# Second attention with one pair of score banks: VectorE's statistics between the reciprocals and the value sums

## The edit

The reciprocals of the denominators become a step of their own, `sums`, with the lag of two samples that they had. VectorE's order in a sample was maxima and subtraction, statistics, reciprocal, division; it becomes maxima and subtraction, reciprocal, statistics, division. No instruction is added or removed, and the other engines' programs are as before.

```diff
-        lags = dict(now=0, lag1=1, lag2=2, lag3=3)
+        lags = dict(now=0, lag1=1, sums=2, lag2=2, lag3=3)
...
+        src2 = m.ps[:, 6:8, :].rearrange("p a (j t) -> p (a j) t", t=P)
+
+        def sums(g, b, s):
+            eng.wait_ge(sum_ps.sem, sum_ps.at(g, s + 1))
+            eng.reciprocal(rec[:, :], src2[:, :, C]).then_inc(rec_sb.sem, 1)
+
         def lag2(g, b, s):
-            eng.wait_ge(sum_ps.sem, sum_ps.at(g, s + 1))
-            src = m.ps[:, 6:8, :].rearrange("p a (j t) -> p (a j) t", t=P)
-            eng.reciprocal(rec[:, :], src[:, :, C]).then_inc(rec_sb.sem, 1)
             eng.wait_ge(rec_sb.sem, rec_sb.at(g, s + 1))
             eng.wait_ge(add_sb.sem, add_sb.at(g, 3 * s - 2) if s else add_sb.at(g - 1, 3 * TS - 2))
-            eng.tensor_tensor(part[:, :, :], src[:, :, 0:C], bc(rec[:, :], [P, H, C]), ALU.mult).then_inc(part_sb.sem, 1)
+            eng.tensor_tensor(part[:, :, :], src2[:, :, 0:C], bc(rec[:, :], [P, H, C]), ALU.mult).then_inc(part_sb.sem, 1)
...
-        rounds(eng, ("now", "lag3", "lag2"), lambda g, b: None, after=after, until=TS + 2,
-               now=now, lag2=lag2, lag3=lag3)
+        rounds(eng, ("now", "sums", "lag3", "lag2"), lambda g, b: None, after=after, until=TS + 2,
+               now=now, sums=sums, lag2=lag2, lag3=lag3)
```

## What the kernel has to compute

```python
# h = h + _L1_attn_ref(_layernorm(h), WQ, WK, WV, Wout, bout)
q = (v @ WQ).reshape(B, S, H, C)          # H = 8 heads, C = 64
k = (v @ WK).reshape(B, S, H, C)
val = (v @ WV).reshape(B, S, H, C)
scores = jnp.einsum('bshc,bthc->bsth', q, k) * SCALE
A = jax.nn.softmax(scores, axis=2)        # over the 128 keys t
u = jnp.einsum('bsth,bthc->bshc', A, val).reshape(B, S, H * C)
return u @ Wout + bout
```

## Baseline

| what | before |
|---|---|
| time, median of 3 | 930.96 us (930.23 to 936.41) |
| the profiled execution's own time | 925.52 us |
| its span | 923.6 us |
| busy: TensorE matmul, VectorE, ScalarE, GpSimd | 859.3, 706.3, 634.7, 517.6 us |
| maxima, L2309, 64 times | 77.9 us, 1218 ns each |
| subtraction, L2312, 64 times | 78.3 us, 1224 ns each |
| value sums divided, L2320, 64 times | 44.2 us, 691 ns each |
| score matmuls, L2272, 256 of them | 72.9 us |

### Its profile

How to read it: one execution, slowest core, us unless ns; L and a number is a source line. 1 busy time by engine, 2 the same in 40 slices (tenths; PEclk the granted TensorE clock), 3 DMA queues, 4 the chain that set the end, 5 groups by cost and what they waited for, 6 DMA issues and landing times.

```text
span 923.6 us, 37147 instructions
## 1 busy us (share of the span) xinstructions
PE 859.3 (93%) x13496; PEld 643.5 (70%) x13496; DVE 706.3 (76%) x1984; ACT 634.7 (69%) x1216; POOL 517.6 (56%) x817
## 2 busy tenths in 40 slices
PE   7899987999799999999999988899999999989998
PEld 3355565777587888888888875566566656557887
DVE  6678656888665778888888877988888888985654
ACT  2455576888667777777877866677777777754544
POOL 0010116987683778888887866556565655553210
PEclk9999999999999999999999999999999999999999
DMA  7633000000000000000000000000000000000101
GB/s 161 185 70 102 1 1 2 1 0 1 1 1 2 3 4 2 0 0 0 0 0 0 1 2 2 1 3 1 0 0 0 0 0 0 1 2 14 28 23 31
DMA packets 10660, 14.90 MB, mean 16 GB/s; under 512 B 8864, under 2 KB 9120, under 8 KB 9760
## 3 DMA queue, kind: packets, MB, share of 16 engines
q1 hardware_dynamic: 10400, 13.39, 6.0%
q10 hardware_dynamic: 192, 0.59, 0.3%
HBM read 11.89 MB, written 2.10 MB: 15 GB/s over the span
## 4 chain that ended last, share of the span: by engine, by line
issue 23%; POOL 18%; PE 16%; DVE 8%; POOLq 2%; DVEq 1%; ACT 0%; ACTq 0%
POOL e_acc L1678 5%; PE ps L2506 4%; POOL a_sum L2210 4%; PE ps L2549 3%; POOL a_sum L2212 2%; PE ps L1752 2%; PE ps L1764 2%; DVE a_rmax L2309 2%; DVE a_diff L2312 2%; POOL a_sum L2214 2%; DVE e_part L1918 2%; PE ps L2272 1%; POOL h L2218 1%; POOL e_fold L1708 1%; PE ps L2539 1%
## 5 line engine op out<-in xcount | busy, mean ns | idle before, releaser
L1989 ACT ACTIVATE e_hid<-ps,cst 128x512 f32<-128x512 f32 x256 | 153.1, 694 | 12.0 <-PE ps L1752 11.1
L1678 POOL TENSOR_TENSOR e_acc<-e_acc,e_part 128x512 f32<-128x512 f32 x96 | 124.4, 1296 | 33.6 <-DVE e_part L1918 30.7
L1764 PEld LDWEIGHTS ps<-ew,e_hid 128*64 128x64 f32 x4096 | 126.1, 138 | 20.4 <-issue 10.1
L1764 PE MATMUL ps<-ew,e_hid 128*64 128x64 f32 x4096 | 136.4, 224 | 1.3 <-DVE e_part L1918 0.7
L1752 PE MATMUL ps<-e_xs,ew 64*128 64x256 f32 x1024 | 124.5, 388 | 0.0
L1918 DVE TENSOR_TENSOR e_part<-ps,e_wt 128x512 f32<-128x512 f32 x128 | 85.2, 684 | 34.4 <-PE ps L1764 31.0
L1752 PEld LDWEIGHTS ps<-e_xs,ew 64*128 64x128 f32 x1024 | 95.9, 189 | 12.8 <-ACT e_hid L1989 1.0
L2210 POOL TENSOR_TENSOR a_sum<-a_part 128x256 f32<-128x256 f32 x64 | 47.1, 736 | 79.4 <-DVE a_part L2320 79.4
L2272 PE MATMUL ps<-a_u,a_xs 64*128 64x512 f32 x256 | 72.9, 645 | 16.0 <-DVE a_diff L2312 13.5
L2365 ACT ACTIVATE a_ex<-a_diff 128x1024 f32<-128x1024 f32 x64 | 67.7, 1058 | 22.2 <-DVE a_diff L2312 22.2
L2309 DVE TENSOR_REDUCE a_rmax<-ps 128x8 f32<-128x1024 f32 x64 | 77.9, 1218 | 3.9 <-PE ps L2272 3.9
(11 more groups left out here) (288 smaller groups left out, 1960.7 us busy)
## 6 DMA issues: line engine op xcount, KB each, us to landing
x_in<-x_dram SPq DMA_DIRECT2D x12, 384.0 KB, 6.3
cst<-cst_dram SPq DMA_DIRECT2D x1, 3133.0 KB, 15.6
out_dram<-e_res SPq DMA_DIRECT2D x16, 128.0 KB, 2.0
ew<-ew_dram SPq DMA_DIRECT2D x1, 1024.0 KB, 8.5
x_in<-x_dram SPq DMA_DIRECT2D x5, 192.0 KB, 4.6
x_in<-x_dram ACTq DMA_DIRECT2D x3, 192.0 KB, 4.2
ew<-ew_dram SPq DMA_DIRECT2D x1, 512.0 KB, 9.3
cst<-cst_dram SPq DMA_DIRECT2D x1, 448.0 KB, 9.2
```

The source lines that it names most:

```text
L1678: eng.tensor_tensor(acc[:, :, :, :], acc[:, :, :, :], part[n % RING][:, :, :, :], ALU.add).then_inc(sum_sb.sem, 1)
L1764: mm = eng.matmul(m.ps[rows, 6 + n % 2, to:to + C], hid[e][:, a:a + C], w2[:, e * C:e * C + C], start=True, stop=True)
L1989: nc.scalar.activation(hid[e][:, :].rearrange("p (r t) -> p r t", r=2), m.ps[:, home(n):home(n) + 2, j * 256:(j + 1) * 256], ACT.Relu, bia ...
```

## On the chip

Faster: a run takes 1.0% less time than it did.

| what | before | after |
|---|---|---|
| time, median of 6 | 929.96 us (925.24 to 936.41) | 919.68 us (918.07 to 923.73) |
| ratio after / before | | 0.9897, 95% interval 0.9853 to 0.9941 |
| the profiled execution's own time | 925.52 us | 920.00 us |
| its span | 923.6 us | 918.2 us |
| first to last row maxima of the second attention | 257.4 us (565.1 to 822.5) | 251.4 us (565.5 to 816.9) |

The kernel is faster by 10.3 us of medians; the interval of the ratio makes that 5.5 to 13.7 us. Three of the six executions before are those of the first median (930.23 to 936.41 us); the other three took 925.24, 925.73 and 929.69 us.

The account below looks back on a forecast made before the run. Two loops compete to pace VectorE: the 3.7 us score loop and GpSimd's chain through h. Gains of 0.4 and 0.1 us make 0.5 a group, over 16 groups 8 us, taken as 7: 924 us, range 920 to 929.

Parts of the forecast that it names:

- the late samples: Second attention, one sample in each group of four: h comes late, interval 4.81 us; forecast to gain 0.4 us in all.
- the reciprocal's place: VectorE's queue in the late sample: reciprocal moved into the statistics' wait for h, so the product follows sooner; 0.31 us.
- an earlier `h`: GpSimd's chain: products made earlier in the sample before bring the late sample's h forward by perhaps 0.1 us.
- the other three samples: Rest of each group of four: within 0.02 to 0.12 us of the score loop's 3.7 us; give 0.1 us together.
- the loop of scores, maxima and subtraction: Second attention, one pair of score banks: 1.22 + 1.22 + 1.13 and about 0.12 us of hand-overs, 3.7 us, unchanged.
- the stage's ends: First and last groups of the second attention, mixed with neighbouring stages; for them 7 us was taken instead of 8.
- strongest danger: Reciprocal, first behind the subtraction, stalls on value matmuls: about 0.1 us on 40 samples, nothing won back, 935 us.
- the wait for `h` stays: VectorE's statistics in the second attention: their wait for h, 22.0 us over the stage, remains, less the 0.1 us.

## Looking back

### Why the prediction held, and where its sizes were off

The main cause of the gain is one instruction taken out from behind a wait. Once in a group of four samples GpSimd normalizes the next group, `h` comes about 1 us late, and VectorE's statistics wait for it. Before, the reciprocal and, after it, the division of the value sums stood behind those statistics although the reciprocal's input was ready. In the late sample that starts at 608.00 us the value matmuls had ended at 610.29, and the statistics, with the reciprocal behind them, began at 611.74:

```profile
609.14 1.15 PE L2296 MATMUL ps<-a_v,a_prob 128*64 128x66 f32 x32
```

With the reciprocal ahead of the statistics the division starts 0.14 us after them and not 0.46, and the late sample's interval falls from 4.81 to 4.51 us in one half of the groups and from 4.82 to 4.39 in the other. That the wait is what made the order matter was shown by taking it away: with the statistics one sample further behind, so that their `h` is always there, the old order took 916.4 us and the new order 915.4 us, 1.0 apart, and eight samples of the loop 31.11 and 31.12 us. With the wait left in, the two orders are 6.05 us of medians apart on that chip (926.07 and 920.02), and the traced stage, from first to last row maxima, 6.0 us (257.4 and 251.4).

Step by step:

- The prediction took the gain from the late samples, 0.31 us for the reciprocal's place and about 0.1 for an earlier `h`. The traces show 0.30 in every second group, where `h` did not come earlier, and 0.43 in the others, where it did. This held, sample by sample.
- It took 0.1 us a group from the other three samples. The sample before the late one gave most of it: in one half of the groups it went from 3.82 to 3.71 us, where its statistics had waited 0.27 us for `h`, in the other from 3.75 to 3.72. The two that follow the first late sample stayed at 3.78 and 3.72 us (3.79 and 3.71 after), near the 3.7 us of the loop of scores, maxima and subtraction.
- It made that 0.5 us a group for 16 groups, 8 us in all, and took 7 because of the stage's ends. Eight samples, two groups, took 32.23 us (600.36 to 632.59) and take 31.37, that is 0.43 us a group. The mis-sized term is the number of groups: up to the last row maxima the statistics wait for `h` only in the 12 groups that run inside the loop, and these gave 5.3 of the stage's 6.0 us. The four groups written out at its ends gave the other 0.7. So the gain taken was 1 us too large.
- It gave 924 us, with 920 as the lowest, and the median came out at 919.68, 0.3 us under that end; the ratio of 0.9897 is faster by over 1%, to which it had given a chance of 0.20. The 10.3 us between the two medians are not a larger gain of the change: with both kernels on one chip again it took 920.02 us against 926.07, a ratio of 0.9941 and so 4.0 to 7.0 us. The step that missed is the base: the 930.96 us of the kernel before, median of three, were 5 us above its median over 18 later executions, and above its own profiled execution (925.52 us). A gain of 6 us counted from 926 is the time that was measured. That the first comparison came out near 10 us is the scatter of the kernel before; why its first executions were longer is not shown.
- Its strongest danger was that the reciprocal, now first behind the subtraction, stalls on the value matmuls. From 604 us to the end of the stage it waited for them 2.0 us in four samples. The two longest, 0.90 and 0.68 us, came behind the last row maxima, so this did not show in the stretch of the maxima.
- It said that the wait for `h` stays. It does in the late samples: 13.8 us in 13 samples, of 22.0 us in 38. Taking it away as well brought 3.6 or 4.6 us of medians more (916.4 or 915.4 us against 920.0) and not 13.8. In the traces the stretch of the maxima became 1.5 to 2.6 us shorter by it; where the rest of the medians' difference lies is not shown. One reason that it is so little is in the trace: TensorE's second projection piece then holds the next sample's scores back, whose interval becomes 4.36 us.

The order of VectorE's queue is what gives a ready instruction a price here. The Trainium skill, page "TensorE: Matmul & The Clock Gate", section "Architectural detail: the array is 16× 32×32, not 1× 128×128", states that VectorE's queue is strictly first in, first out. The traces agree: before, the reciprocal started at 611.89, 0.15 us behind statistics that had idled for `h` 1.27 us, while after the change it started at 610.38, at the end of the subtraction.

### What to carry to other kernels

In an in-order queue, put what is already released ahead of what still waits, above all where something later in the queue depends on it; the gain here was the ready work with its hand-over (0.31 us, of which 0.19 the reciprocal), and only in the turns in which the wait is real, so count those turns in the trace. Check what the next engine has in that turn before hoping for the whole wait: here 13.8 us of it were worth 3.6 to 4.6 us of medians and 1.5 to 2.6 us in the traced stage. And where a change is worth half a per cent, take the base from more than three executions, or compare the stage in the two traces.

### What the runs showed of the hardware that was not expected

In most samples without a long wait the new order did not shorten VectorE's chain from subtraction to division. Before, the reciprocal started 0.14 us after the statistics and the division 0.31 to 0.33 after the reciprocal; after, the statistics start 0.32 us after the reciprocal and the division 0.14 after the statistics: 0.46 us both ways. So it is in 24 of the 48 samples inside the loop over the groups. Another 12 are the late ones, and in the 12 right behind these the statistics start 0.24 us after the reciprocal, 0.38 us in all. In the two first and two last groups, which are written out, the same steps are shorter: 0.14 and 0.22 before, 0.11 and 0.12 after, so there the exchange saves 0.13 us without any wait. The queue's own instructions of the statistics' line in the trace after (engine, operation, times; ns minimum, median, maximum; first and last start):

```profile
L2327 DVE BATCH_NORM_STATS2 stat<-h x64: 173/227/229, 582.1 to 830.7; - x48, 128x6 f32<-128x64 f32 x16
L2327 DVEq FUSED_REGOPS  x48: 93/93/105, 603.2 to 787.7; - x48
```

Only the 48 samples of the loop have these register instructions of 93 ns, and the first starts at 603.2, between a reciprocal at 603.08 and its statistics at 603.41. That they are the 0.2 us between 0.11 and 0.32 is argued from their place and not tried.

A VectorE instruction's record (its start and length in the profile) also runs past the start of the next: the statistics' record is 0.23 us long, and the division starts 0.14 us into it. The Trainium skill, page "Perfetto Trace Analysis", section "Optimizing Scalar/DVE Operations", gives the data-access overhead of an instruction as engine-busy time and states that the profiled latency is about twice this, since the half that acknowledges the write overlaps with the next instruction. The traces agree that the ends overlap: by 0.09 us for the statistics (0.23 against 0.14), and by 0.08 us for the division before the change, whose record is 0.69 us long and which the maxima follow after 0.61 us (612.20 and 612.81).
